# First projection of a routed feed-forward layer on one Trainium2 core: weights stationary, result transposed

## What was changed

The first projection is computed as its transpose. W1 and its bias of the block's expert are copied by VectorE from the array of all experts into one of two fixed tiles (`up_w`, 128 x 1158 values), the weights of that tile are stationary, and the transposed tokens move. The result is the transposed hidden layer, which goes to the second projection without the six transposes and their copies. W1's last 64 rows lie as two halves side by side: columns 0 to 383 on partitions 0 to 63, columns 384 to 767 on partitions 64 to 127; the last 64 rows of the tokens are copied to both halves, and the matmuls over them use the halves in turn. The bias is now the bias operand of ReLU. The biases of all experts are loaded and transposed once at the start (one DMA, one transpose and one copy more), and the scratch space of the start is laid out anew over the weights' array.

```diff
 ROWS = SPARE + 8 * (SR - T // 2)
-WCOLS = 2 * H + HC * C
+HH = H // 2
+UPC = H + HH + HC
+WCOLS = UPC + HC * C
 ...
+        b1_cols = sb("b1_cols", [128, E, HC])
+        up_w = [sb(f"up_w{i}", [128, UPC]) for i in range(2)]
 ...
 
 ...
         ysum = [flat[:, H + i * C:H + (i + 1) * C] for i in range(2)]
 ...
+            tail = A[CA:C, :].rearrange("c (x n) -> x c n", x=2)
+            return ((dst[:, 0:H], A[0:CA, :]), (dst[:, H:H + HH], tail),
+                    (dst[:, UPC:].rearrange("p (k c) -> p k c", k=HC), wB[ee].rearrange("a (k p) c -> p (a k) c", p=128)))
 
         def expert(e):
             return experts[:, e, :]
 
 ...
+            sp.dma_start(b1_in, b1.rearrange("e (k p) -> (e k) p", p=128)).then_inc(s_sm, 16)
 ...
             def load_slow(e):
 ...
-            last.then_inc(t_pre, 1)
+                mm(pV[0:w, c * 64 + 8:c * 64 + 16], pr_in[:, c0:c0 + w], nT_sb, start=True, stop=True)
+            tr(pV[:, 128:128 + E * HC], b1_in, ident[0:E * HC, 0:E * HC]).then_inc(t_pre, 1)
 ...
@@ -699,42 +710,36 @@
             def transpose_slots(j, r, t, guard):
                 pe.wait_ge(xs_in[r], 16 * t + 16)
                 if guard:
-                    pe.wait_ge(sx_ok, 2 * j)
+                    pe.wait_ge(sx_ok, 3 * j)
                 tr(pX[:, 0:128], xs[r][:, 0:CA], ident)
                 tr(pX[0:CT, 128:256], xs[r][:, CA:C], ident).then_inc(sx_ps, 1)
 
-            def up(j, par, guard, ew):
-                pe.wait_ge(sx_ok, 2 * j + 2)
+            def up(j, par, guard):
+                pe.wait_ge(sx_ok, 3 * j + 3)
+                pe.wait_ge(w1_ok, j + 1)
                 if guard:
                     pe.wait_ge(relu_ok, 2 * (j - 1))
-                for i, (c0, w) in enumerate(((0, 512), (512, 256))):
-                    o = U[i][par][:, 0:w]
-                    mm(o, sxa[par], experts[:, bass.ds(ew, 1), c0:c0 + w].rearrange("p a w -> p (a w)"), start=True, stop=False)
-                    last = mm(o, sxt[par][:], experts[0:CT + 1, bass.ds(ew, 1), H + c0:H + c0 + w].rearrange("p a w -> p (a w)"),
-                              start=False, stop=True)
+                for p in range(3):
+                    for x_ in range(2):
+                        c0 = (3 * x_ + p) * 128
+                        mm(U[x_][par][:, p * 128:(p + 1) * 128], up_w[par][:, c0:c0 + 128], sxa[par],
+                           start=(p == 0), stop=False, skip_group_check=True)
+                for p in range(3):
+                    for x_ in range(2):
+                        rows, c0 = slice(CT * x_, CT * x_ + CT), H + p * 128
+                        last = mm(U[x_][par][:, p * 128:(p + 1) * 128], up_w[par][rows, c0:c0 + 128], sxt[par][rows, :],
+                                  start=False, stop=(p == 2), skip_group_check=True)
                 last.then_inc(u_ps, 1)
 
-            def transpose_hidden(j, par, guard):
-                if guard:
-                    pe.wait_ge(hT_a, j)
-                    pe.wait_ge(hT_v, j)
-                for k in range(HC):
-                    if k == 0:
-                        pe.wait_ge(hid_ok, 2 * j + 1)
-                    if k == 4:
-                        pe.wait_ge(hid_ok, 2 * j + 2)
-                    o = pQ if k < 3 else pR
-                    last = tr(o[:, (k % 3) * 128:(k % 3 + 1) * 128], hid[par][:, k * 128:(k + 1) * 128], ident)
-                last.then_inc(hT_ps, 1)
-
-            def down(j, guard, ew):
-                pe.wait_ge(hT_a, j + 1)
-                pe.wait_ge(hT_v, j + 1)
+            def down(j, par, guard, ew):
                 if guard:
                     pe.wait_ge(ys_ok, j)
                 for k in range(HC):
-                    last = mm(pV[:, 0:C], hidT[:, k, :],
-                              experts[:, bass.ds(ew, 1), 2 * H + k * C:2 * H + (k + 1) * C].rearrange("p a w -> p (a w)"),
+                    if k % 3 == 0:
+                        pe.wait_ge(hid_ok, 2 * j + 1 + k // 3)
+                    c0 = UPC + k * C
+                    last = mm(pV[:, 0:C], hid[par][:, k * 128:(k + 1) * 128],
+                              experts[:, bass.ds(ew, 1), c0:c0 + C].rearrange("p a w -> p (a w)"),
                               start=(k == 0), stop=(k == HC - 1))
                 last.then_inc(y2_ps, 1)
 
@@ -746,19 +751,18 @@
             pe.wait_ge(sc_done, 16 * TOPK * 2 * B)
             keep_warm(WARM_DRAIN)
             transpose_slots(0, 0, 0, False)
-            up(0, 0, False, expert_of(0))
+            up(0, 0, False)
             transpose_slots(1, 1, 0, True)
 
             def ffn(t, r, guard, ahead=2):
 
                 j, par = 4 * t + r, r % 2
-                e_next, e = expert_of(j + 1) if ahead else None, expert_of(j)
-                transpose_hidden(j, par, guard)
+                e = expert_of(j)
                 if ahead:
-                    up(j + 1, 1 - par, guard, e_next)
+                    up(j + 1, 1 - par, guard)
                 if ahead > 1:
                     transpose_slots(j + 2, (r + 2) % 4, t + (r + 2) // 4, True)
-                down(j, guard, e)
+                down(j, par, guard, e)
@@ -888,20 +892,20 @@
                 if guard:
                     act.wait_ge(u_ps, j - 1)
                 sc.copy(sxa[par], pX[:, 0:128]).then_inc(sx_ok, 1)
-                sc.copy(sxt[par][0:CT, :], pX[0:CT, 128:256]).then_inc(sx_ok, 1)
+                for x_ in range(2):
+                    sc.copy(sxt[par][CT * x_:CT * x_ + CT, :], pX[0:CT, 128:256]).then_inc(sx_ok, 1)
 
             def relu_tile(j, par, guard):
                 act.wait_ge(u_ps, j + 1)
+                act.wait_ge(w1_ok, j + 1)
                 if guard:
                     act.wait_ge(hid_ok, 2 * (j - 1))
-                sc.activation(relu[par][:, 0:512], pS[par][:], ACT.Relu).then_inc(relu_ok, 1)
-                sc.activation(relu[par][:, 512:768], pT[par][:, 0:256], ACT.Relu).then_inc(relu_ok, 1)
-
-            def hidT_half(j, guard):
-                act.wait_ge(hT_ps, j + 1)
-                if guard:
-                    act.wait_ge(y2_ps, j)
-                sc.copy(hidT[:, 0:3, :], pQ[:, 0:384].rearrange("p (k t) -> p k t", k=3)).then_inc(hT_a, 1)
+                for k in range(HC):
+                    ins = sc.activation(relu[par][:, k * 128:(k + 1) * 128],
+                                        (pS if k < 3 else pT)[par][:, (k % 3) * 128:(k % 3 + 1) * 128],
+                                        ACT.Relu, bias=up_w[par][:, H + HH + k:H + HH + k + 1])
+                    if k % 3 == 2:
+                        ins.then_inc(relu_ok, 1)
 
             act.wait_ge(tab_ok, 1)
             tile(0, 0, False)
@@ -910,7 +914,6 @@
 
             def ffn(t, r, guard, ahead=2):
                 j, par = 4 * t + r, r % 2
-                hidT_half(j, guard)
                 if ahead > 1:
                     tile(j + 2, par, True)
                 if ahead:
 ...
+            v.tensor_copy(b1_cols[:].rearrange("p e k -> p (e k)"), pV[:, 128:128 + E * HC])
 ...
@@ -1017,9 +1019,11 @@
 
                 def expert_part(i, e):
 
-                    rows, cols = ((slice(0, 128), slice(0, H)), (slice(0, CT), slice(H, 2 * H)), (slice(0, 128), slice(2 * H, WCOLS)))[i]
+                    rows, cols = ((slice(0, 128), slice(0, H)), (slice(0, 128), slice(H, H + HH)), (slice(0, 128), slice(UPC, WCOLS)))[i]
                     gate = mg[rows, i // 2, e:e + 1]
                     ins = v.scalar_tensor_tensor(expert(e)[rows, cols], stage_s[rows, cols], gate, expert(e)[rows, cols], ALU.mult, ALU.add)
+                    if i == 0:
+                        v.tensor_copy(expert(e)[:, H + HH:UPC], b1_cols[:, e, :])
                     if i == 2:
                         ins.then_inc(wprep, 1)
 
@@ -1244,18 +1248,16 @@
             dve.wait_ge(tab_ok, 1)
 
             def square(j, par, guard):
-                for i, cols in enumerate((slice(0, 512), slice(512, H))):
+                for i in range(2):
                     dve.wait_ge(relu_ok, 2 * j + 1 + i)
                     if guard and i == 0:
-                        dve.wait_ge(hT_ps, j - 1)
-                    r_ = relu[par][:, cols]
-                    v.tensor_tensor(hid[par][:, cols], r_, r_, ALU.mult).then_inc(hid_ok, 1)
-
-            def hidT_half(j, guard):
-                dve.wait_ge(hT_ps, j + 1)
-                if guard:
-                    dve.wait_ge(y2_ps, j)
-                v.tensor_copy(hidT[:, 3:6, :], pR[:, 0:384].rearrange("p (k t) -> p k t", k=3)).then_inc(hT_v, 1)
+                        dve.wait_ge(y2_ps, j - 1)
+                    r_ = relu[par][:, i * HH:(i + 1) * HH]
+                    v.tensor_tensor(hid[par][:, i * HH:(i + 1) * HH], r_, r_, ALU.mult).then_inc(hid_ok, 1)
+
+            def stage_up(j, par):
+                e = dve.value_load(tabi[0:1, bass.ds(BLOCKS + j, 1)], min_val=0, max_val=E - 1)
+                v.tensor_copy(up_w[par][:].unsqueeze(1), experts[:, bass.ds(e, 1), 0:UPC]).then_inc(w1_ok, 1)
 
```

(47 more changed lines are left out.)

## The computation

```python
def body(acc, p):
    wf1, ws1, hf1, mg1, bb1, wf2, ws2, hf2, mg2, bb2, ge = p
    W1 = wf1 + mg1 * ws1 + hf1                        # 192 x 768
    h = jnp.square(jnp.maximum(flat_x @ W1 + bb1, 0.0))
    W2 = wf2 + mg2 * ws2 + hf2                        # 768 x 192
    y = h @ W2 + bb2
    return (acc + ge[:, None] * y, None)
```

## Where the time went without the edit

| | before |
|---|---|
| median of 3 runs | 838.93 us (838.84 to 840.74) |
| the profiled execution | 839.58 us |
| span in its profile | 837.5 us |
| PE busy | 721.5 us (86%) |
| DVE busy | 415.3 us (50%) |
| ACT busy | 256.8 us (31%) |
| POOL busy | 254.7 us (30%) |
| granted PE clock, 40 to 520 us | 0.70 |
| granted PE clock, 600 to 780 us | 1.00 |
| PE busy, 600 to 780 us | 180.00 us of 180.00 |

### One profiled run, no edit

One profiled execution on the slowest core, in us unless ns is written; L12 is line 12 of the kernel. 1 busy time (PEld: TensorE's weight loads), 2 busy tenths in 40 slices (PEclk: granted clock), 3 DMA queues, 4 the chain that ended last, 5 costly groups with the idle time before them and its releaser, 6 DMA issues.

```text
span 837.5 us, 14149 instructions
## 1 busy us (share of the span) xinstructions
PE 721.5 (86%) x3997; PEld 531.2 (63%) x3998; DVE 415.3 (50%) x1210; ACT 256.8 (31%) x703; POOL 254.7 (30%) x333
## 2 busy tenths in 40 slices
PE   1826699899999989999999974599999999999993
PEld 1826466666666666666655653477777777777772
DVE  0442555577666767767565545043344433344431
ACT  1202233244443334443233320032223323223320
POOL 4011212225335161443506242122222222222222
PEclk9965857667777667787665785799999999999997
DMA  9322835656366673655665010212222222222221
GB/s 266 93 82 62 197 73 161 117 144 130 79 155 135 174 140 98 145 120 138 133 161 93 22 39 14 76 24 40 33 38 38 36 35 38 34 37 38 38 33 15
DMA packets 73676, 73.73 MB, mean 88 GB/s; under 512 B 10148, under 2 KB 64126, under 8 KB 73574
## 3 DMA queue, kind: packets, MB, share of 16 engines
q1 hardware_dynamic: 53404, 52.66, 24.2%
q0 software_dynamic: 18848, 19.66, 15.8%
q10 hardware_dynamic: 1376, 0.82, 0.5%
HBM read 45.48 MB, written 16.55 MB: 74 GB/s over the span
## 4 chain that ended last, share of the span: by engine, by line
PE 75%; DVE 7%; DMA 5%; issue 5%; ACT 4%; SPq 2%; POOL 1%; ACTq 0%; DVEq 0%; POOLq 0%
PE pV L736 11%; PE pQ L572 8%; PE pV L659 7%; PE pS L712 5%; PE pS L540 5%; PE pS L713 5%; PE pT L554 4%; PE pT L713 3%; PE pT L712 3%; PE pQ L727 2%; PE pR L727 2%; PE pT L514 2%; DMA stage_s<-in_L_attn_w_qkv 1%; PE pX L583 1%; ACT qk_hi L851 1%
## 5 line engine op out<-in xcount | busy, mean ns | idle before, releaser
L826 ACT ACTIVATE probs<-pT 89x356 f32<-89x356 f32 x192 | 88.9, 463 | 231.6 <-PE pT L554 231.4
L1090 DVE TENSOR_REDUCE mx<-pS 89x2 f32<-89x356 f32 x192 | 97.1, 519 | 106.0 <-PE pS L540 104.6
L1377 POOL DMA_INDIRECT out_rows<-work,xs x52 | 80.2, 1542 | 220.2 <-DVE work L1267 184.3
L1252 DVE TENSOR_TENSOR vboth<-stage_s 128x512 f32<-128x512 f32 x104 | 53.4, 556 | 171.1 <-ACT stage_s L897 171.1
L736 PE MATMUL pV<-experts,work 128*128 x624 | 110.2, 327 | 0.9 <-DVE work L1258 0.9
L736 PEld LDWEIGHTS pV<-experts,work 128*128 128x128 f32 x624 | 100.2, 190 | 1.3 <-issue 1.1
L540 PE MATMUL pS<-kdiag,qpack 96*89 96x356 f32 x192 | 88.3, 461 | 2.5 <-DVE mx L1090 2.1
L554 PEld LDWEIGHTS pT<-qpack,kdiag 98*89 98x89 f32 x384 | 75.0, 208 | 19.4 <-issue 10.3
L572 PE MATMUL pQ<-probs,vboth 89*32 89x178 f32 x512 | 86.8, 430 | 0.4 <-ACT probs L826 0.4
L554 PE MATMUL pT<-qpack,kdiag 98*89 98x178 f32 x384 | 81.9, 304 | 5.3 <-DMA qpack<-mT 5.3
L1321 POOL DMA_INDIRECT slots<-slot_rows,rowi x64 | 60.9, 952 | 35.6 <-DVE slot_rows L1211 18.9
(11 more groups left out here) (226 smaller groups left out, 1313.1 us busy)
## 6 DMA issues: line engine op xcount, KB each, us to landing
xs<-slots SPq DMA_DIRECT2D x52, 97.0 KB, 1.9
experts<-in_L_ffn_w_fast SPq DMA_DIRECT2D x8, 576.0 KB
stage_s<-in_L_ffn_w_slow SPq DMA_DIRECT2D x8, 576.0 KB, 7.9
experts<-in_L_ffn_h_fast POOLq DMA_DIRECT2D x8, 576.0 KB, 11.9
qpack<-qk_hi SPq DMA_DIRECT2D x32, 133.5 KB
kdiag<-qk_hi SPq DMA_DIRECT2D x64, 66.8 KB
experts<-in_L_ffn_w_fast SPq DMA_DIRECT2D x8, 384.0 KB
stage_s<-in_L_ffn_w_slow SPq DMA_DIRECT2D x8, 384.0 KB, 5.9
```

Of the source, the lines that this page charges most:

```text
L826: sc.activation(probs[:, u % 2].rearrange("p h t -> p (h t)"), pT[u % 2][0:HT, 0:2 * T], ACT.Exp).then_inc(ex_ok[u % UR], 1)
L1090: v.tensor_reduce(mx[:, :, pp, a], pS[u % 2][0:HT, 0:2 * T].rearrange("p (h t) -> p h t", h=2), AX.X, ALU.max).then_inc(mx_ok[u % UR], 1)
L1252: v.tensor_tensor(hid[par][:, cols], r_, r_, ALU.mult).then_inc(hid_ok, 1)
L1377: g.indirect_dma_start(out, bass.IndirectOffsetOnAxis(ap=xs[r][:, C + 1:C + 2].bitcast(U32), axis=0), ygate[r % 2], None, compute_op=ALU.a ...
```

## On the chip

Change in run time: +3.1%.

The kernel got slower. The changed kernel takes 858.95 us (median of 4 runs, 858.17 to 861.99), the kernel before 838.88 us beside it (median of 4, 830.11 to 840.74); the ratio is 1.031 (95% interval 1.024 to 1.037). The profiled execution of the changed kernel took 859.4 us. Executions of one and the same kernel lie up to 2% apart, and every ratio here is formed from its fast runs alone, so that it can differ by about 1% from the quotient of the medians beside it.

The account below looks back on a forecast made before the run. TensorE set the 5.44 us block period before; afterwards the rows' round trip (5.04 us), with longer ScalarE and VectorE work, would give 5.1 us. Saving 0.34 us in some 50 blocks, 17 us, gave 822 us, 812 to 840 in 8 of 10.

Parts of the forecast that it names:

- TensorE needs 4.8 us a block or less: Block loop: dropping six hidden transposes removes 0.65 of TensorE's 5.44 us a block; the first projection stays at 2.40 us.
- its last rows did overlap: First projection: if the array's halves overlap, up to half its tail goes too; worth nothing, as the round trip limits.
- The round trip is the next limit, at 5.04 us a block: Block loop: a row load awaits the add of four blocks earlier, so the period can't fall below 5.04 us.
- the slack over two blocks: Row loads: rows land 0.9 us before their transpose, about 0.8 on average, so the period can drop 0.4 us.
- ScalarE and VectorE work slightly longer behind the row transposes: 5.1 us: Block loop: slightly longer ScalarE and VectorE work behind the row transposes puts the period at 5.1 us, not 5.04.
- the way to the other side: Strongest way to a slowdown (slower: 0.13): the copy, some 1.35 us, delays GpSimd's add equally; 5.78 us a block, 856 us.
- The forecast's own sum: Block loop: 0.34 us saved in each of some 50 blocks, 17 us; the copy fits in VectorE's slack.
- the 1.35 for which no row stands: VectorE's copy to the fixed tiles: some 1.35 us assumed, though also called three times a 384-column copy of 0.55 us.
- The attention stage keeps its time within a microsecond: Attention stage before the block loop: its time was to stay the same within a microsecond.

## Review

### Why the prediction was wrong

The main cause: the change made the round trip of the rows the limit of the loop and then lengthened it. A block's rows are loaded only after the add of four blocks earlier has landed. This ring serves two blocks a turn; it needed about 10 us before, hidden under the 10.9 us that TensorE took for two blocks, and takes about 11.5 us after. The output now waits in VectorE's queue behind the next block's squares, and these behind six narrow ReLUs. With the output put ahead of the squares, and nothing else changed, the kernel took 833.5 us instead of 859.0.

- *TensorE needs 4.8 us a block or less* (the six transposes' 0.65 us gone, the projection's 2.40 us kept). Right. With the row numbers copied out, so that a row load no longer waits for an add, the changed kernel ran at 4.53 us a block with TensorE never waiting: its own time. The projection took 2.3 us, and its last rows did overlap: on the two halves of the array pairs of matmuls start within 0.01 us of each other (703.59 and 703.59, 703.70 and 703.71 us). That is what the Trainium skill, "TensorEngine Tiling (Array Packing)", sections "Key Properties" and "Gotcha 1: PSUM Pressure", states of row tiles: they work side by side, each into its own PSUM bank.
- *The round trip is the next limit, at 5.04 us a block.* Right: with the output put ahead of the squares and the copy cut to 8 columns (which leaves out each block's own weights) the period was 5.05 us and the kernel took 820.2 us. That it comes out to 0.01 us is partly luck: the slack over two blocks was 1.0 us in the trace and not 0.8 to 0.9 (a block's rows landed 1.10 us before their transpose, and 0.12 of that stays even where TensorE waits for them), and in this kernel the output still came 0.11 us later than in the kernel before, which makes 5.03. The kernel before, with the row load freed from the add in the same way, took 837.6 us, 1.004 of its own time: the round trip had not been its limit.
- *ScalarE and VectorE work slightly longer behind the row transposes: 5.1 us.* This is the step that failed. I allowed 0.06 us a block, 0.12 us a turn; the output came 1.25 us later behind the row transpose (2.49 to 3.74 us). Behind the row transposes ScalarE now has a third copy of the tokens, which starts the first ReLU 0.40 us later (0.72 us after the first copy, not 0.32), and six ReLUs of 128 columns in place of two wide ones, 1.66 us and not 0.87. Together these are 1.19 of the 1.25 us. With two wide ReLUs, which leave out the bias, the output came after 2.94 us and the kernel took 831.6 us. The Trainium skill, "ScalarE: Activation LUTs", section "What ACT_TABLE_LOAD costs", states of an ACTIVATE with a bias column about 280 ns + 0.833 ns a column, and 93 ns of overlap back to back; by that six of 128 columns would take 1.9 us, an estimate. The trace's 386 ns for one agrees; the six took less, 1.66 us, as each starts 0.25 to 0.26 us behind the last. What turned this into time was the order of VectorE's queue, which the prediction did not look at: in one block the second projection was over at 708.39 us, but its output stood behind squares that ended at 709.38.
- *The copy runs as the add is issued and delays it by as much (the way to the other side, 5.78 us a block, 856 us).* Its figure came close to the 5.73 us and 859 us measured, but mostly by luck: the effect is real, and much smaller than allowed. The forecast's own sum had it at nothing. The copy takes 0.77 us, not the 1.35 for which no row stands (three times the 0.55 us would be 1.65), and makes the add land 0.3 us later (3.8 us after its issue, not 3.5). Cut to 8 columns and nothing else changed, it gave back 8 us of the 20. Before the change VectorE had no such copy beside the add. The Trainium skill, "SBUF — State Buffer", section "SBUF: two separate sides", says that while VectorE copies fp32 from SBUF to SBUF, GpSimd can't write the descriptors of its DMAs. The trace agrees: a copy that ends 0.40 us after the add begins makes it 0.29 us longer than 1.54, one that ends 0.72 us after makes it 0.59 us longer.
- *The attention stage keeps its time within a microsecond.* Not decided. The loop began 6.0 us later in the profile of the changed kernel (542.4, not 536.4), but five more profiles with the same code up to there put it between 530.6 and 542.9 us. Of the 20 us measured, the loop accounts for 14.0; the rest is of the size of that spread.

The sum of a turn closes: 10.94 us before, less about 1.0 of slack, plus 1.25 for the output and 0.3 for the add make 11.5; two periods of 5.73 us are 11.46.

### What to carry to other kernels

When a change takes work from the limiting engine, find the next ring of waits, and go round it with the new duration and the new place in its queue of every step on it: what hid under the limiting engine before now counts. A queue's order is part of such a ring: an output that feeds a slow round trip belongs ahead of work that is needed later, and in this kernel that order alone is worth 25 us. It brings the changed kernel back to the time of the kernel before (0.998), no further. Where a buffer is held only for a few bytes (here 128 row numbers), copying these out can free it early: that took the changed kernel to 801.5 us, 4.3% under the kernel before, while the same edit gave the kernel before nothing.

### What the runs showed of the hardware that I had not expected

- A copy of 1,158 fp32 columns from SBUF to SBUF took VectorE 0.77 us, while one of 384 columns out of PSUM took 0.55 us in the kernel before: three times the columns for 1.4 times the time.
- The adds' issue on GpSimd stretched from 1.54 us to 1.83 and 2.13 us beside that copy, and was back at 1.54 us with the copy cut to 8 columns.
- Six 128-column ReLUs with a bias column start 0.25 to 0.26 us apart. Of the three 128-column copies out of PSUM before them the second starts 0.16 us behind the first, the third 0.28 us behind the second. A 384-column ReLU takes 0.49 us, and the next starts 0.39 us behind it. Cutting a wide activation in three to give each piece its own bias cost 0.8 us per block on ScalarE.
- In the changed kernel with the row numbers copied out, the step from matmuls on all 128 rows of the array to those on its halves takes 0.20 us from start to start, where those on all rows are 0.11 us apart, and the step back to all rows 0.20 us again. On the halves, pairs are 0.11 us apart. The projection as a whole took 2.30 us, and 2.40 us before.
- With TensorE waiting 30.0 us of 180 for rows, its granted clock in that stretch stayed at 0.99, the 2.4 GHz level.
